# Three of 64 exponential tiles of each two attention units made on VectorE as a power of two times a fifth-degree series

**Profiler page.** One profiled execution on the slowest core, in us unless ns is written; L12 is line 12 of the kernel. 1 busy time (PEld: TensorE's weight loads), 2 busy tenths in 40 slices (PEclk: granted clock), 3 DMA queues, 4 the chain that ended last, 5 costly groups with the idle time before them and its releaser, 6 DMA issues. The chain is left out here.

```text
span 1683.2 us, 26269 instructions
## 1 busy us (share of the span) xinstructions
PE 1422.7 (85%) x9107; PEld 531.5 (32%) x9107; DVE 717.2 (43%) x1823; ACT 1348.7 (80%) x1565; POOL 464.6 (28%) x457
## 2 busy tenths in 40 slices
PE   5479999999999999999999997564555648999996
PEld 3212222222222222222222222443224523444442
DVE  6412111222212123222121122576855759888886
ACT  2489999999999999999999995563499625566664
POOL 6400000000000010000000001583633515666665
PEclk8789999999999999999999998896777759999998
DMA  3402000000000010000100002000000036565560
GB/s 86 130 26 54 19 19 11 24 18 8 21 18 21 9 24 19 10 20 19 23 6 24 18 6 80 1 1 1 0 0 0 1 67 149 120 136 123 119 130 21
DMA packets 75792, 66.63 MB, mean 40 GB/s; under 512 B 38134, under 2 KB 53238, under 8 KB 75286
## 3 DMA queue, kind: packets, MB, share of 16 engines
q1 hardware_dynamic: 74764, 64.52, 16.1%
q10 hardware_dynamic: 912, 0.57, 0.1%
HBM read 53.62 MB, written 9.31 MB: 37 GB/s over the span
## 5 line engine op out<-in xcount | busy, mean ns | idle before, releaser
L825 ACT ACTIVATE prob<-ps_s 128x1024 f32<-128x1024 f32 x1024 | 938.9, 1392 | 2.1 <-PE ps_s L760 2.1
L777 PE MATMUL ps_o<-prob,vts 128*32 128x512 f32 x4096 | 546.4, 605 | 0.8 <-ACT prob L825 0.8
L760 PE MATMUL ps_s<-qts,kts 64*128 64x512 bf16 x2048 | 354.7, 385 | 28.1 <-POOLq L964 4.4
L961 POOL TENSOR_TENSOR ors<-ovar,minus_half 128x4 f32<-128x4 f32 x64 | 64.6, 1009 | 878.5 <-DVE ovar L868 878.5
L848 DVE RECIPROCAL rec<-ps_o 128x8 f32<-128x8 f32 x64 | 13.2, 207 | 555.0 <-PE ps_o L791 555.0
L760 PEld LDWEIGHTS ps_s<-qts,kts 64*128 64x128 bf16 x2048 | 96.3, 93 | 338.2 <-ACT prob L825 302.7
L2137 POOL TENSOR_TENSOR d_all<-s_sb,d_all 128x512 f16<-128x512 f32 x136 | 165.1, 1216 | 128.0 <-ACT d_all L1703 128.0
L791 PEld LDWEIGHTS ps_o<-sel_sb,stack 128*128 128x128 f32 x512 | 75.9, 188 | 213.1 <-issue 211.3
L1770 ACT ACTIVATE s_sb<-py_w,g_scale 128x512 f32<-128x512 f32 x136 | 93.2, 686 | 58.2 <-PE py_w L1550 57.2
L1703 ACT CAST d_all<-s_sb 128x512 f16<-128x512 f32 x136 | 83.4, 613 | 63.2 <-DVE s_sb L2018 62.1
L777 PEld LDWEIGHTS ps_o<-prob,vts 128*32 128x32 f32 x4096 | 80.6, 108 | 143.4 <-issue 141.4
(11 more groups left out here) (299 smaller groups left out, 1661.4 us busy)
## 6 DMA issues: line engine op xcount, KB each, us to landing
d_all<-w_by_expert SPq DMA_DIRECT2D x64, 512.0 KB, 8.0
q_by_part<-q_parts SPq DMA_DIRECT2D x8, 384.0 KB, 2.7
k_by_part<-k_parts SPq DMA_DIRECT2D x8, 384.0 KB, 3.0
kts<-k_by_part SPq DMA_DIRECT2D x32, 96.0 KB
qts<-q_by_part SPq DMA_DIRECT2D x64, 48.0 KB
xs<-in_x SPq DMA_DIRECT2D x8, 256.0 KB, 5.6
kts<-k_by_part SPq DMA_DIRECT2D x32, 64.0 KB
qts<-q_by_part SPq DMA_DIRECT2D x64, 32.0 KB
```

The source lines that it names most:

```text
L760: last = pe.matmul(ps_s[:, buf * WIDE + x, :], kts[rows, hp, kt * P:(kt + 1) * P], qts[rows, qp, r * 512:(r + 1) * 512], start=True, stop= ...
L777: mm = pe.matmul(ps_o[VW * j:VW * (j + 1), r, :], vts[:, hp, kt, :], prob[:, n % RING, x, :], start=(kp == 0), stop=(kp == KP - 1))
L825: act.activation(prob[:, n % RING, 0:WIDTHS[g], :].rearrange("p a n -> p (a n)"), ps_s[:, buf * WIDE:buf * WIDE + WIDTHS[g], :].rearrange( ...
L961: pool.tensor_tensor(ors[:], ovar[:], minus_half[:], ALU.pow).then_inc(ors_ready, 1)
```

**Timings so far.**

- time, median of 3 runs: 1685.01 us (1683.98 to 1685.37)
- the profiled execution's own time: 1684.98 us
- its span: 1683.2 us
- ScalarE busy: 1348.7 us (80%)
- TensorE busy: 1422.7 us (85%)
- VectorE busy: 717.2 us (43%)
- GpSimd busy: 464.6 us (28%)
- granted TensorE clock, mean: 0.929

**Task.**

```python
q = (x @ Wq).reshape(b, n, 2 * H, D).transpose(0, 2, 1, 3) * D ** (-0.5)   # H = 8, D = 8
k = (x @ Wk).reshape(b, n, 2 * H, D).transpose(0, 2, 1, 3)
v = (x @ Wv).reshape(b, n, H, 2 * D).transpose(0, 2, 1, 3)
scores = jnp.einsum('bhqd,bhkd->bhqk', q, k)
attn = jax.nn.softmax(scores, axis=-1).reshape(b, H, 2, n, n)
w_diff = attn[:, :, 0] - lam * attn[:, :, 1]
o = jnp.einsum('bhqk,bhkd->bhqd', w_diff, v)
mu = o.mean(-1, keepdims=True)
var = ((o - mu) ** 2).mean(-1, keepdims=True)
o = (o - mu) * jax.lax.rsqrt(var + LN_EPS) * ln_g + ln_b
```

**Change tried.** In three of every four halves the last key tile (16th) is scored second, and VectorE makes its exponential in place of ScalarE. For this the queries are scaled so that the scores are in units of log2(e) x 17/64, and ScalarE's exponential undoes it by its scale. VectorE copies the scores out of PSUM with a lower bound (`take`), rounds to an integer and a rest, shifts the integer into the exponent field (`split`), sums the series in four steps (`horner`) and multiplies both (`put`). The tile is needed by the last value product of the half. The normalisation of the half before is put between these steps. VectorE's loop over the halves is unrolled, and TensorE makes two totals steps together.

```diff
+VEC_EVERY = 4
+VEC_HALVES = (0, 1, 2)
+KAPPA = 17.0 / 64.0
+Q_SCALE = D ** -0.5 / LN2 * KAPPA
+E_SCALE = LN2 / KAPPA
+ROUND = 1.5 * 2.0 ** 23 + 127.0
...
+            def order(half):
+                return [0, VEC_KT] + list(range(1, VEC_KT)) if by_vector(half) else list(range(KT))
...
 TensorE, values(v):
-                    n, x = group_of(4 * v + 3)
-                    pe.wait_ge(exp_done[n % BUFS], n // BUFS + 1)
+                    for kt in (2 * kp, 2 * kp + 1):
+                        if kt == VEC_KT and by_vector(half):
+                            pe.wait_ge(vec_done, vec_before[half] + 1)
+                        else:
+                            n = group(half, kt)
+                            pe.wait_ge(exp_done[n % BUFS], n // BUFS + 1)
...
-                    half, part = (v - KP - 1) // KP, (v - KP - 1) % KP
+                    half, part = (v - KP - 1) // KP, 2 * ((v - KP - 1) % KP)
                     if half >= 0 and part < 4:
                         totals(half, part)
+                        totals(half, part + 1)
...
 ScalarE:
-                                   ACT.Exp).then_inc(exp_done[buf], 1)
+                                   ACT.Exp, scale=E_SCALE).then_inc(exp_done[n % BUFS], 1)
-                for n in range(B * NU * GROUPS_U):
-                    exps(n)
+                for half in range(HALVES):
+                    for kt in range(KT - by_vector(half)):
+                        exps(half, kt)
...
 VectorE:
+                def take(half):
+                    n = group(half, VEC_KT)
+                    buf = n % BUFS
+                    dve.wait_ge(scores_ready[buf], n // BUFS + 1)
+                    dve.tensor_scalar(rest_2[:], ps_s[:, 2 * buf:2 * buf + 2, :].rearrange("p a n -> p (a n)"),
+                                      -126.0 * KAPPA, None, ALU.max).then_inc(exp_done[buf], 1)
+                    dve.wait_ge(exp_done[buf], n // BUFS + 1)
+                def split():
+                    vc(dve.tensor_scalar(power[:], rest_2[:], 1.0 / KAPPA, ROUND, ALU.mult, ALU.add))
+                    vc(dve.tensor_scalar(series[:], power[:], ROUND, KAPPA, ALU.subtract, ALU.mult))
+                    vc(dve.tensor_tensor(rest_2[:], rest_2[:], series[:], ALU.subtract))
+                    vc(dve.tensor_scalar(power[:].bitcast(I32), power[:].bitcast(I32), 23, None, ALU.logical_shift_left))
+                def horner(k):
+                    vc(dve.scalar_tensor_tensor(series[:], rest_2[:] if k == 4 else series[:], SERIES[k], rest_2[:],
+                                                ALU.add, ALU.mult))
+                def put(half):
+                    dve.scalar_tensor_tensor(vec_prob[:, vec_before[half] % 2, :, :].rearrange("p a n -> p (a n)"), series[:],
+                                             SERIES[0], power[:], ALU.add, ALU.mult).then_inc(vec_done, 1)
+                def half_unit(half):
...
+                    elif by_vector(half):
+                        take(half)
+                        if half:
+                            evacuate(half - 1)
+                        split()
+                        horner(4)
+                        horner(3)
+                        if half:
+                            variance(half - 1)
+                        horner(2)
+                        if half:
+                            normalise(half - 1)
+                        horner(1)
+                        put(half)
+                    elif half:
+                        evacuate(half - 1)
+                        variance(half - 1)
+                        normalise(half - 1)
```

More of the change, by code:

```diff
@@ L43 @@
 KT = 16
-WIDTHS = [2] * 32
-WIDE = 2
 BUFS = 3
@@ L48 @@
 LAG = 3
+VEC_EVERY = 4
+VEC_HALVES = (0, 1, 2)
 SAFE = 64.0
+KAPPA = 17.0 / 64.0
+LN2 = 0.6931471805599453
+Q_SCALE = D ** -0.5 / LN2 * KAPPA
+E_SCALE = LN2 / KAPPA
+ROUND = 1.5 * 2.0 ** 23 + 127.0
+SERIES = (1.0000001192092896, 2.609494209289551, 3.4046552181243896, 2.9617831707000732, 1.943744421005249)
 ONE = 1
@@ L276, in attention_layer @@
         vts = sbt("vts", [P, 2, KT, VW], F32)
-        prob = sbt("prob", [P, RING, WIDE, 512], F32)
+        prob = sbt("prob", [P, RING, 2, 512], F32)
+        vec_prob = sbt("vec_prob", [P, 2, 2, 512], F32)
+        power = sbt("power", [P, 1024], F32)
+        rest_2 = sbt("rest_2", [P, 1024], F32)
+        series = sbt("series", [P, 1024], F32)
         raw_w = sbt("raw_w", [P, 6 * KF, P], F32)
@@ L443, in high @@
                         act.wait_ge(k_stored[c % 2], 16 * (c // 2))
-                    act.mul(parts[Q][:, c % 2, 0, :], ps_q[c % 2][:], D ** -0.5).then_inc(q_high, 1)
+                    act.mul(parts[Q][:, c % 2, 0, :], ps_q[c % 2][:], Q_SCALE).then_inc(q_high, 1)
                     act.wait_ge(k_ready, c + 1)
@@ L496, in remainder @@
                         dve.wait_ge(k_low, c - 1)
-                    dve.scalar_tensor_tensor(rest[Q][:, c % 2, :], ps_q[c % 2][:], D ** -0.5, parts[Q][:, c % 2, 0, :],
+                    dve.scalar_tensor_tensor(rest[Q][:, c % 2, :], ps_q[c % 2][:], Q_SCALE, parts[Q][:, c % 2, 0, :],
                                              ALU.mult, ALU.subtract).then_inc(q_rest, 1)
@@ L675, in pt @@
                 return pctx.enter_context(nc.psum_tensor(name, shape, dt))
-            ps_s = pt("ps_s", [P, BUFS * WIDE, 512], F32)
+            ps_s = pt("ps_s", [P, BUFS * 2, 512], F32)
             ps_o = pt("ps_o", [P, 2, 512], F32)
@@ L695, in attention_layer @@
             from_one = sem("from_one")
+            vec_chain = sem("vec_chain")
+            vec_done = sem("vec_done")
             NU = 2 * H
-            GROUPS_U = len(WIDTHS)
-            FIRST = [sum(WIDTHS[:g]) for g in range(GROUPS_U)]
             HALVES = B * NU * 2
@@ L702, in attention_layer, with by_vector, group, exp_index @@
             Q_LOADS, K_LOADS, V_LOADS = 16 * 8, 16 * 6, 16 * 4
[L704 to L708, removed]
+            VEC_KT = KT - 1
+            def by_vector(half):
+                return half % VEC_EVERY in VEC_HALVES
+            vec_before = [sum(by_vector(g) for g in range(half)) for half in range(HALVES + 1)]
+            def order(half):
+                return [0, VEC_KT] + list(range(1, VEC_KT)) if by_vector(half) else list(range(KT))
+            def group(half, kt):
+                return KT * half + order(half).index(kt)
+            def exp_index(half, kt):
+                return KT * half - vec_before[half] + kt
             @block.sync
@@ L746, in _, with scores @@
             def _(pe):
-                def scores(n):
-                    U, g = n // GROUPS_U, n % GROUPS_U
+                def scores(half, kt):
+                    U, r, n = half // 2, half % 2, group(half, kt)
                     hd, qp, hp, buf = U // 2, U % 2, (U // 2) % 2, n % BUFS
-                    if g == 0:
+                    if n % (2 * KT) == 0:
                         pe.wait_ge(q_in[qp], Q_LOADS * (hd + 1))
@@ L756, in scores @@
                         pe.wait_ge(exp_done[buf], n // BUFS)
-                    for x in range(WIDTHS[g]):
-                        r, kt, i = (FIRST[g] + x) // 32, (FIRST[g] + x) // 2 % KT, (FIRST[g] + x) % 2
+                    for i in range(2):
                         rows = slice(ROW * i, ROW * (i + 1))
-                        last = pe.matmul(ps_s[:, buf * WIDE + x, :], kts[rows, hp, kt * P:(kt + 1) * P],
+                        last = pe.matmul(ps_s[:, 2 * buf + i, :], kts[rows, hp, kt * P:(kt + 1) * P],
                                          qts[rows, qp, r * 512:(r + 1) * 512], start=True, stop=True)
@@ L764, in values @@
                 def values(v):
-                    U, r, kp = v // (2 * KP), v // KP % 2, v % KP
+                    half, kp = v // KP, v % KP
+                    U, r = half // 2, half % 2
                     qp, hp = U % 2, (U // 2) % 2
@@ L771, in values @@
                         pe.wait_ge(read[r], ONE + U)
-                    n, x = group_of(4 * v + 3)
-                    pe.wait_ge(exp_done[n % BUFS], n // BUFS + 1)
+                    for kt in (2 * kp, 2 * kp + 1):
[4 more added lines that the diff above has]
+                            pe.wait_ge(exp_done[n % BUFS], n // BUFS + 1)
                     for j in range(4):
                         kt, i = 2 * kp + j // 2, j % 2
-                        n, x = group_of(4 * v + j)
-                        mm = pe.matmul(ps_o[VW * j:VW * (j + 1), r, :], vts[:, hp, kt, :], prob[:, n % RING, x, :],
+                        if kt == VEC_KT and by_vector(half):
+                            weights = vec_prob[:, vec_before[half] % 2, i, :]
+                        else:
+                            weights = prob[:, exp_index(half, kt) % RING, i, :]
+                        mm = pe.matmul(ps_o[VW * j:VW * (j + 1), r, :], vts[:, hp, kt, :], weights,
                                        start=(kp == 0), stop=(kp == KP - 1))
@@ L800, in values_and_totals, with last_group @@
                         values(v)
```

(78 more changed lines are left out.)

**Estimate beforehand.** VectorE's loop was to bound attention: three halves of 14.4 us and one of 14.1 make 57.3 us against 58.7, saving about 22 us over 16 sets, later stages unchanged; forecast 1663 us, range 1642 to 1692 us.

**Effect.** The kernel needs nearly the same time, 0.37% more.

| | before | after |
|---|---|---|
| time, median (lowest to highest) | 1683.98 us (1679.96 to 1686.35) | 1690.37 us (1683.76 to 1695.5) |
| ratio after/before, 95% interval | | 1.0037 (1.0026 to 1.0048) |
| span of the profiled execution | 1683.2 us | 1685.3 us |
| first to last evacuation in attention | 109.1 to 1032.7: 923.6 us | 104.2 to 1037.1: 932.9 us |

The kernel became slower by 0.4%, some 6 us. An evacuation is VectorE's copy of a half's sums out of PSUM, one for each half. The profiled executions differ by 2.1 us only: attention started 4.9 us earlier in the one of after, and what follows it took 2.3 us less. That start was anywhere between 104.2 and 110.3 us in the profiles of this study, also between kernels with the same code ahead of it; the span from the first to the last evacuation leaves it out, and there attention is 9.3 us longer.

A forecast was written before the change was run, and what follows sets the result against it.

The forecast's parts named there:

- the wait hidden behind that step: Attention, VectorE's loop: the 1.32 us wait for GpSimd's root is hidden behind a series step, leaving scaling at 0.3 us.
- 14.4 us: Attention, half with a vector tile: VectorE's loop takes 14.4 us and sets the pace, where ScalarE would need only 13.75 us.
- my other terms: VectorE's loop: evacuation 0.69, split 3 x 0.73 + 1.2, steps 4.8, variance 2.3, scaling 0.3, product 1.2, gaps 0.4, take 1.3.
- ScalarE's gain of 44 us: Attention: ScalarE makes 48 exponential tiles fewer at 0.917 us, saving 44 us if nothing else becomes the limit.
- 57.3: Attention, four halves: 3 x 14.4 + 14.1 = 57.3 us against 58.7 us before.
- The strongest way to the other side: Full-rate integer shift, half a microsecond more per TensorE wait: 15.2 us a half, near 1700 us; chance of slower 0.20.

**Why the prediction was wrong.**

I forecast 1663 us, faster than the 1683.98 us of before; the kernel takes 1690.37 us, ratio 1.0037 (1.0026 to 1.0048). The measured time lies inside the range that I gave (1642 to 1692 us), but on the other side of the kernel before. Below, the loop is VectorE's work from one evacuation (its copy of a half's sums out of PSUM) to the next, and the root is the reciprocal root that GpSimd makes for the normalisation.

- **The main cause: a wait for GpSimd's reciprocal root stands in VectorE's loop in every half with a vector tile but the first, 0.97 us each time, 47 times.** This is the step that failed: I had put a series step of VectorE's (1.22 us) beside the root, and as VectorE had waited 1.32 us for the root before, I called the wait hidden behind that step and put it at nothing. But the root, 1.01 us by itself, took 1.91 us with that step beside it. With the scaling moved behind one more step, all work kept, the kernel took 1662.56 us, ratio 0.9871 (0.9842 to 0.9899): 28 us less, and what I had forecast. It is not the whole 46 us of the waits, as another limit stands close behind (below). With no step beside it the root took 1.01 us in all halves; VectorE then waited 1.12 us for it, unhidden, and the kernel took 1703.92 us.
- **That VectorE's loop and not ScalarE would set the pace was right.** The loop took 14.92 us in place of the 14.67 us of a half before. I had made it 14.4 us: without the wait it would have been 13.95, so my other terms were together 0.45 us too large. ScalarE's gain of 44 us, three tiles of 0.917 us in each four halves, was lost at its stops for scores, behind TensorE, which waited for the vector tile: 0.94 us on record at the edge at 517 us, 40.2 us in all, and more from start to start, as a stop also costs the overlap of two tiles.
- **What the loop consists of was wrong in one step.** I added up all VectorE work from evacuation to evacuation. But between the evacuation and the normalisation stand TensorE's totals steps, which add up what was copied out. With a series step of 1.26 us taken out ahead of that point, they came 6.40 and 6.46 us after the evacuation, and the change had filled that time almost exactly, with 6.57 us. So VectorE waited 1.13 to 1.19 us for the totals, and the kernel took 1686.09 us, ratio 1.0018 (1.0006 to 1.0031). With a step taken out behind it, it took 1665.5 us, ratio 0.9878 (0.9862 to 0.9895).
- **The forecast time was reached for a wrong reason when the wait was gone.** The kernels with the scaling moved behind one more step (1662.56 us) or behind the final product as well (1668.11 us), and the one without the last step (1665.5 us), all came to 14.36 or 14.37 us a vector half, with VectorE idle for 0.5 to 0.9 us of it. In the first and the last of them four halves were added up and took 57.31 us. I had forecast 57.3, but from VectorE's loop, and this was no longer VectorE's limit: that the numbers meet is luck. ScalarE alone would need 61 x 0.917 = 55.9 us for the four. The 1.4 us between are 22 us over the kernel, half of the possible gain. In the trace with the scaling behind one more step most of it lies at the two edges from one vector half to the next: from start to start 15 tiles took 14.33 us there (507.72 to 522.05), 0.58 us more than 15 x 0.917, so two edges make 1.16 of the 1.4 us; 0.29 us of each is on record as ScalarE waiting. At such an edge TensorE's last value product (520.58) stands in front of the scores (521.56) that ScalarE waits for; as the second tile of the next half is VectorE's, ScalarE has one tile less in stock at that point. That this is the cause is argued; no run tried another order, and it stays open.
- **A small term was left out.** VectorE's preparation of weights for the later layers was in its idle time before; in the loop it costs. The eight halves with it took 122.75 us, where two sets of four without it take 117.9 us: 4.9 us. Before, the eight halves with it took 117.39 us, hardly more than two sets of 58.67. Together: 16 sets of 58.95 in place of 57.3 us are 26 us, and with 4.9 us for the preparation the forecast of 1663 becomes 1694 us, near the measured 1690.
- **What I feared was not what happened.** The strongest way to the other side was to be an integer shift as slow as a full-rate pass, some 1.2 us for 1024 columns, with half a microsecond more for each wait of TensorE. The shift took 0.69 us (694 ns, mean), like the other one-source passes. TensorE did wait 0.57 us for the vector tile, but only because VectorE's loop was late: with the scaling moved that wait was gone. And the rest of the change costs at most some 3 us: without vector tiles the kernel took 1683.15 us, ratio 1.0001 (0.9984 to 1.0018).

**What to carry to other kernels.**

When work is given to an engine that had time to spare, write down the loop that it closes, from the result that it delivers to the buffer that it needs back, with every answer that it waits for from other engines; here the loop got shorter only where a pass was taken out behind such an answer, and a pass taken out ahead of it became a wait. A wait that is to be hidden behind a pass has to be priced with that pass running, as the pass may hold up the very engine that is waited for. And a fixed job, such as preparing weights, that was free in idle time is to be charged once the engine is in the loop.

**What the runs showed of the hardware that was not expected.**

GpSimd's root, an instruction on 128 x 4 values, takes 1.01 us by itself. It took 1.91 us in the halves where VectorE ran a two-input pass of 1.22 us beside it. Its record began 0.17 us after the pass (510.88 and 510.71 us) and ended 0.86 us after the pass's end at 511.93. That is little less than the 1.01 us of a whole root, as if it had hardly begun while the pass ran. The Trainium skill, SBUF — State Buffer, section "SBUF: two separate sides", says that GpSimd and VectorE share a pair of ports, that a VectorE instruction with two SBUF inputs takes it against a GpSimd instruction that reads SBUF, and that whichever starts first has it for its whole length. For the first pass this trace agrees: 1.91 us, and 1.01 us without it. No run here put a pass with one SBUF input beside the root.

It was no lasting hold: with a second such pass straight behind the first, the root still took 1.91 us and ended at 504.00 us, while the second pass ran until 504.40. Nor was VectorE delayed by the root: the two passes took 2.48 us together, twice 1.22 and a gap, and two such steps with no root beside them took the same 2.48 us (those that start at 512.86 us in the kernel with nothing beside the root). So for the second pass the trace differs from that rule: root and pass ran side by side, and the pass was not longer for it.
